# Three unread products of x and the weights between TensorE's eighth projection and the rotary tables, in an attention layer on eight cores

## The chip, the cores and the metric

The kernel runs on one Trainium2 chip, as one program on all 8 of its cores. Cores 0 to 3 are on one die, 4 to 7 on the other. The metric is the device time in microseconds of the slowest core. The cores exchange nothing: each has all of x and the weights, and computes 256 of the 2048 queries.

## The reference

x is 1 x 2048 x 128 in f32, with 16 heads of 64. Cut to what matters:

```
q, k, v = split(x @ qkv_w.T)                     # 16 heads of 64
q, k    = rope(q, c, s), rope(k, c, s)           # c, s = cos, sin of pos * rope_freqs
kb      = -p * log1p(a * |pos_k - pos_q|)        # p, a per head
attn    = softmax(q @ k.T / 8 + kb)
x       = layernorm(x + (attn @ v) @ out_w.T)
x       = layernorm(x + x @ sign(weight).T)
```

## The kernel before, in words

Each engine has its own instruction stream, written out by hand, and the streams meet in semaphores. Heads go in pairs (8 pairs, 128 columns of weights each), the core's 256 queries in two tiles of 128, the keys in four chunks of 512.

**The opening.** ScalarE's and SyncE's queues load positions, weights and x; the key chunks of x come into `xT` in four DMAs. VectorE works out the rotary angles and ScalarE their sines in `prob` (used as scratch), VectorE the cosines from the sine of half the angle. TensorE meanwhile does the projections of the first pair, plain and with swapped halves: the list `OPENING` is the first eight projections (Q, QR, then K and KR of key chunks 0, 1 and 2), then nine table jobs, then K and KR of chunk 3. A table job multiplies a 0/1 matrix `sel` by the rows of cosines or sines, and so spreads them over the partitions; TC and TS (line 367) use 32 rows of the array and 512 columns, TQ (lines 362 and 363) uses 128 rows and 2 x 256 columns. Each job has a PSUM bank of its own (`opening_banks`: the four of `sc_ps`, three `g_ps` and `o_ps`, then again from the first), and ScalarE empties the banks in the order of the jobs, counting `proj_out` up (`empty`). A job from the ninth on waits until the job before it in its bank has been emptied. Ahead of the first table job TensorE also waits for `sel_in`, `sel_done`, `cosines` and `sines`. ScalarE works out the sines (lines 681 to 686) between its fourth and its fifth emptying. VectorE then rotates the first pair's keys (lines 517 to 520).

**The fill and the loop.** `FILL` and `LAST_FILL` hold the projections that stand ahead of the loop, with the first score steps (`score`, line 385) between them. The loop has 32 steps; in each TensorE transposes probabilities (line 400), projects for later pairs (lines 352, 356), computes scores for four steps ahead (line 385) and multiplies by the values (line 415), in the order of `loop_order`. VectorE adds the distance bias and finds the maxima (line 537), ScalarE does the exponentials (line 697), GpSimd rotates the later pairs (lines 331 to 335), and SyncE's queue brings the rows of biases (`toe`). An f32 product shows in the trace as two matmul records, called halves below.

Of the kernel before, what the change touches and what calls it, by code (L numbers as in the profile page):

```python
# [23 lines left out]
W = S // 4  # L24
# [74 lines left out]
def layer(nc, a):  # L99
    with ExitStack() as ctx:  # L100
        def sb(name, shape, dt=F32):
            return ctx.enter_context(nc.sbuf_tensor(name + "_t", shape, dt))

        def psum(name, shape):
            return ctx.enter_context(nc.psum_tensor(name, shape, F32))

        def sem(name):
            return ctx.enter_context(nc.semaphore(name))

        xT = sb("xT", [P, S])  # L110
# [25 lines left out]
        sc_ps = psum("sc_ps", [P, 4, BANK])  # L136
# [9 lines left out]
        w_first = raw[2][:].rearrange("p a b -> p (a b)")[:, 0:4 * P].rearrange("p (n c) -> p n c", n=4)  # L146
# [25 lines left out]
        proj_done, proj_out = sem("proj_done"), sem("proj_out")  # L172
# [165 lines left out]
        def _(pe):  # L338
# [88 lines left out]
            for job in OPENING:  # L427
                if job[0] == "K":
                    pe.wait_ge(xT_in[job[2]], 16)
                if job == TABLES[0]:  # L430
                    pe.wait_ge(sel_in, 64)
                    pe.wait_ge(sel_done, 2)
                    pe.wait_ge(cosines, 6)
                    pe.wait_ge(sines, 6)
                project(job)
# [350 lines left out]
```

## Time and profile before

| what | us |
|---|---|
| median of 3 runs | 300.85 (300.75 to 301.26) |
| the profiled execution's own time | 300.51 |
| its span, slowest core (6) | 298.7 |
| its span, fastest core (0) | 291.5 |
| TensorE busy in the span of core 6 | 277.4 (93%) |
| VectorE, ScalarE, GpSimd busy | 161.1, 153.6, 114.1 |

A span runs from the first to the last instruction of a core; the time of an execution is a little longer than the slowest core's span. PE is TensorE's matmuls, PEld its weight loads, DVE VectorE, ACT ScalarE and POOL GpSimd. PEclk is TensorE's granted clock as a share of 2.4 GHz, as a mean over a stretch; in the records it is either 1.00 (2.4 GHz) or 0.50 (1.2 GHz). No clock below 1.00 is recorded ahead of a core's first rise, so the duration of the products tells of the time before it. A line of the timeline merges instructions of one form: start, time, engine, line, what they write and read, how many, and in brackets the idle time of the engine ahead of them with what ended it. L and a number is a line of the kernel.

### The profile page before, as it was taken

The numbers are of one execution on the slowest core, as the hardware profiler recorded it, in microseconds if no ns is written. First come the engines' busy times: TensorE is split into PE (matmuls) and PEld (weight loads), VectorE is DVE, ScalarE is ACT, GpSimd is POOL, SyncE is SP. The second block draws the span as 40 slices with busy tenths as digits, with TensorE's granted clock in tenths as the row PEclk, the third lists the DMA queues.
The fourth block names the chain that finished last, engine by engine and source line by source line (L and its number), as shares of the span: only waits on it lengthen the run. The fifth ranks groups of instructions, "written<-read, shape, count | busy, mean of one in ns | idle before, by whom it ended". The sixth has DMA issues, their size and how long they took to land.

```text
span 298.7 us, 5598 instructions; the slowest of 8 cores (291.5 to 298.7 us)
## 1 busy us (share of the span) xinstructions
PE 277.4 (93%) x2204; PEld 189.6 (63%) x2204; DVE 161.1 (54%) x338; ACT 153.6 (51%) x235; POOL 114.1 (38%) x52
## 2 busy tenths in 40 slices
PE   0969999999999999999999999999999999999972
PEld 0423466677676676667676767666677777667861
DVE  4728634345455454455554555445455667767443
ACT  1475656855454455555453554555544444555531
POOL 0400019999929073462719090816455000000000
PEclk9975899999999999999999999999999999999995
DMA  4599668569037410763049303742077000000000
GB/s 127 187 156 246 154 140 215 183 161 297 3 79 212 144 26 20 136 226 81 0 97 283 82 0 81 210 119 53 2 162 227 0 2 0 3 3 0 2 0 18
DMA packets 13146, 30.90 MB, mean 103 GB/s; under 512 B 2752, under 2 KB 6208, under 8 KB 13120
## 3 DMA queue, kind: packets, MB, share of 16 engines
q1 hardware_dynamic: 12112, 28.81, 37.1%
q10 hardware_dynamic: 1008, 1.74, 1.8%
q8 instruction: 17, 0.28, 0.4%
q14 instruction: 9, 0.07, 0.1%
HBM read 22.01 MB, written 0.28 MB: 75 GB/s over the span
## 4 chain that ended last, share of the span: by engine, by line
PE 72%; DVE 11%; issue 10%; DMA 3%; ACT 2%; DVEq 1%; SPq 0%; POOL 0%
PE sc_ps L385 17%; PE g_ps L400 16%; PE o_ps L415 12%; PE g_ps L356 11%; PE g_ps L352 10%; DVE prob_t L537 5%; DVE y_t L580 3%; DMA p_c_t<-bias_p 3%; PE g_ps L422 2%; PE g_ps L367 1%; PE sc_ps L367 1%; DVEq L579 0%; PE g_ps L349 0%; ACT L677 0%; PE sc_ps L476 0%
## 5 line engine op out<-in xcount | busy, mean ns | idle before, releaser
L537 DVE CUSTOM_DVE_ANT_0 prob_t<-sc_ps,toe_t 128x1024 f32<-128x1024 f32 x64 | 77.1, 1223 | 69.6 <-PE sc_ps L385 51.2
L704 ACT ACTIVATE pT_t<-g_ps 128x512 f32<-128x512 f32 x64 | 34.7, 595 | 98.0 <-PE g_ps L400 98.0
L331 POOL TENSOR_TENSOR raw_t<-raw_t,rope_t_t 128x1152 f32<-128x1152 f32 x14 | 36.9, 2633 | 101.8 <-DMA rot_t<-raw_t 101.8
L415 PEld LDWEIGHTS o_ps<-pT_t,v_t 128*64 128x64 f32 x1024 | 55.2, 137 | 22.2 <-issue 21.9
L400 PE MATMUL g_ps<-ident_t,prob_t 128*128 128x128 f32 x512 | 67.4, 277 | 0.6 <-DVE y_t L580 0.6
L556 DVE COPY pT_t<-g_ps 128x512 f32<-128x512 f32 x64 | 41.2, 686 | 44.1 <-PE g_ps L400 44.1
L385 PE MATMUL sc_ps<-raw_t 64*128 64x512 f32 x256 | 64.0, 618 | 0.1
L697 ACT ACTIVATE prob_t<-prob_t,neg_max_t 128x2048 f32<-128x2048 f32 x32 | 63.9, 1996 | 0.0
L415 PE MATMUL o_ps<-pT_t,v_t 128*64 128x128 f32 x1024 | 63.0, 276 | 0.0
L400 PEld LDWEIGHTS g_ps<-ident_t,prob_t 128*128 128x128 f32 x512 | 56.1, 141 | 7.3 <-issue 5.7
L385 PEld LDWEIGHTS sc_ps<-raw_t 64*128 64x128 f32 x256 | 22.3, 188 | 30.2 <-issue 26.6
L356 PE MATMUL g_ps<-wv_t,xT_t 128*128 128x128 f32 x256 | 34.7, 281 | 3.5 <-DVE y_t L580 3.5
L335 POOL TENSOR_TENSOR raw_t<-raw_t,rot_t 128x1152 f32<-128x1152 f32 x14 | 36.9, 2634 | 1.1
L332 POOL TENSOR_TENSOR rot_t<-rot_t,rope_t_t 128x1152 f32<-128x1152 f32 x14 | 36.9, 2636 | 0.0
L356 PEld LDWEIGHTS g_ps<-wv_t,xT_t 128*128 128x128 f32 x256 | 30.8, 191 | 8.9 <-DVE y_t L580 6.1
L352 PE MATMUL g_ps<-xT_t,wk_t 128*128 128x512 f32 x56 | 29.3, 623 | 0.0
L647 ACT ACTIVATE v_t<-g_ps 128x512 f32<-128x512 f32 x32 | 18.9, 597 | 17.6 <-PE g_ps L356 17.6
L671 ACT ACTIVATE raw_t<-g_ps 128x512 f32<-128x512 f32 x31 | 18.3, 589 | 2.9 <-PE g_ps L352 2.9
L352 PEld LDWEIGHTS g_ps<-xT_t,wk_t 128*128 128x128 f32 x56 | 8.9, 188 | 4.2 <-issue 2.4
L580 DVE SCALAR_TENSOR_TENSOR y_t<-g_ps,inv_sum_t,y_t 128x128 f32<-128x128 f32 x32 | 10.9, 342 | 0.7 <-PE g_ps L422 0.2
L422 PE MATMUL g_ps<-wo_t,o_sb_t 128*128 128x256 f32 x32 | 10.1, 396 | 0.4 <-DVE o_sb_t L563 0.4
L349 PE MATMUL sc_ps<-xqT_t,raw_t 128*128 128x256 f32 x4 | 2.0, 666 | 7.0 <-DMA xqT_t<-xqT 7.0
(93 smaller groups left out, 124.2 us busy)
## 6 DMA issues: line engine op xcount, KB each, us to landing
toe_t<-rows SPq DMA_DIRECT2D x16, 576.0 KB, 8.2
toe_t<-rows SPq DMA_DIRECT2D x16, 512.0 KB, 9.1
rot_t<-raw_t SPq DMA_DIRECT2D x56, 144.0 KB, 2.6
xT_t<-xT ACTq DMA_DIRECT2D x4, 256.0 KB, 8.1
v_t<-wv SPq DMA_DIRECT2D x2, 256.0 KB, 4.7
wo_t<-wo SPq DMA_DIRECT2D x2, 256.0 KB, 13.8
wk_t<-wkT SPq DMA_DIRECT2D x1, 384.0 KB, 14.0
wq_t<-wqT SPq DMA_DIRECT2D x1, 384.0 KB, 14.2
```

The source lines that it names most:

```text
L331: nc.gpsimd.tensor_tensor(r, r, half_of(cos_t, half), ALU.mult).then_inc(pool_step, 1)
L332: nc.gpsimd.tensor_tensor(t, t, half_of(sin_t, half), ALU.mult).then_inc(pool_step, 1)
L335: nc.gpsimd.tensor_tensor(r, r, t, ALU.add).then_inc(k_added, 1)
L352: mm = nc.tensor.matmul(bank, w, xT[:, W * job[2]:W * job[2] + W], start=True, stop=True)
L356: mm = nc.tensor.matmul(bank[:, P * i:P * i + P], xT[:, P * b:P * b + P], wv[:, P * job[1]:P * job[1] + P], start=True, stop=True)
L385: mm = nc.tensor.matmul(sc_ps[:, 2 * h + c], k[rows, qt, HALF:HK], k[rows, half, W * c:W * c + W], start=True, stop=True)
L400: mm = nc.tensor.transpose(tile[:, b, h, :], prob[u % 2][h][:, k0:k0 + P], ident[:])
L415: mm = nc.tensor.matmul(o_ps[D * h:D * h + D, 0:P], v_sb[pair % V_RING][:, n, D * h:D * h + D], pT[:, t % PT_RING, b, h, :], start=(n == 0 ...
L537: vec.tensor_tensor_reduce(prob[u % 2][h][:, HALF * half:HALF * half + HALF], sc_ps[:, 2 * h:2 * h + 2].rearrange("p a b -> p (a b)"), toe ...
L556: vec.tensor_copy(pT[:, t % PT_RING].rearrange("p b h q -> p (b h q)"), general(("T", t))[:]).then_inc(copied[1], 1)
L697: sca.activation(prob[u % 2][h], prob[u % 2][h], ACT.Exp, bias=neg_max[:, u % 2, h:h + 1], scale=-1.0, accum_out=row_sum[:, u % RING, h:h ...
L704: sca.activation(pT[:, t % PT_RING].rearrange("p b h q -> p (b h q)"), general(("T", t))[:], ACT.Copy).then_inc(copied[0], 1)
```

## The change

TensorE gets one wait and three products between the eighth projection of `OPENING` and the waits of the first table job. The wait is for four emptied banks; by then the fourth bank of `sc_ps`, where the three products go one over the other, is free. They multiply the first weights (128x128) by the first key chunk of x (128x512) and nobody reads them; the first table job to use the bank overwrites it. No other engine has a new instruction, and no semaphore counts them.

```diff
                 if job == TABLES[0]:
+
+                    pe.wait_ge(proj_out, 4)
+                    for _ in range(3):
+                        nc.tensor.matmul(sc_ps[:, 3], w_first[:, 0], xT[:, 0:W], start=True, stop=True)
                     pe.wait_ge(sel_in, 64)
                     pe.wait_ge(sel_done, 2)
```

On TensorE, at the end of the first eight projections, the order of the instructions with their waits differs so (xT_in are the landings of x's chunks; L352 is a projection of keys, L367 a table job):

```order
 L352 MATMUL g_ps<-xT_t,raw_t 128x512 [waits xT_in2]
 L352 MATMUL o_ps<-xT_t,raw_t 128x512
+L434 MATMUL sc_ps<-xT_t,raw_t 128x512 [waits proj_out]
+L434 MATMUL sc_ps<-xT_t,raw_t 128x512 x2
 L367 MATMUL sc_ps<-prob_t,sel_t 128x512 [waits sines,cosines,proj_out,sel_done,sel_in]
 L367 MATMUL sc_ps<-prob_t,sel_sin_t 128x512 [waits proj_out]
```

The three products stand ahead of the first table job's waits; everything else keeps its place.

## Rows read from the trace of the kernel before

**Rows 1.** Spans of all cores and their mean granted clock.

```profile
core 0: 291.5 us, clock 0.992
core 1: 297.4 us, clock 0.976
core 2: 292.5 us, clock 0.993
core 3: 298.5 us, clock 0.971
core 4: 296.5 us, clock 0.970
core 5: 291.7 us, clock 0.994
core 6: 298.7 us, clock 0.965
core 7: 295.9 us, clock 0.976
```

**Rows 2.** Busy time by engine in stretches: core 6, then core 0.

```profile
core 6: us, PE busy (x) PEld busy (x) DVE busy (x) ACT busy (x) POOL busy (x), PEclk, DMA share, GB/s
...
20.00:30.00 10.00, 10.00 (x21) 3.79 (x18) 6.14 (x9) 5.35 (x10) 0.00 (x0) 0.50 0.89 221
...
60.00:280.00 220.00, 215.90 (x1905) 153.87 (x1906) 121.80 (x255) 114.11 (x165) 93.87 (x36) 1.00 0.34 92
...
20.00:30.00 10.00, 10.00 (x38) 4.92 (x39) 9.32 (x13) 8.62 (x16) 0.00 (x0) 1.00 1.00 269
60.00:280.00 220.00, 215.92 (x1911) 154.42 (x1908) 121.70 (x257) 113.54 (x164) 87.61 (x34) 1.00 0.28 87
```

**Rows 3.** Timeline of TensorE: first table products, cores 0 to 7 in order.

```profile
17.92 1.13 PE L367 MATMUL sc_ps<-prob_t,sel_t 32*128 32x512 f32 x4 [0.80 <-DVE prob_t L510]
19.11 1.18 PE L367 MATMUL sc_ps<-prob_t,sel_t 32*128 32x512 f32 x4 [2.10 <-ACT raw_t L671]
18.93 1.13 PE L367 MATMUL sc_ps<-prob_t,sel_t 32*128 32x512 f32 x4 [0.78 <-DVE prob_t L510]
18.82 2.08 PE L367 MATMUL sc_ps<-prob_t,sel_t 32*128 32x512 f32 x4 [3.16 <-ACT raw_t L671]
17.69 1.13 PE L367 MATMUL sc_ps<-prob_t,sel_t 32*128 32x512 f32 x4 [1.29 <-DVE prob_t L510]
18.14 1.13 PE L367 MATMUL sc_ps<-prob_t,sel_t 32*128 32x512 f32 x4 [0.44 <-DVE prob_t L510]
18.22 1.89 PE L367 MATMUL sc_ps<-prob_t,sel_t 32*128 32x512 f32 x4 [2.42 <-DVE prob_t L510]
17.64 1.13 PE L367 MATMUL sc_ps<-prob_t,sel_t 32*128 32x512 f32 x4 [1.67 <-DVE prob_t L510]
```

**Rows 4.** Timeline of ScalarE: the fourth emptying, core 6, then core 2.

```profile
14.68 0.61 ACT L671 ACTIVATE rot_t<-sc_ps 128x512 f32<-128x512 f32 x1
...
15.38 0.61 ACT L671 ACTIVATE rot_t<-sc_ps 128x512 f32<-128x512 f32 x1
```

**Rows 5.** Timeline of TensorE: two rows of core 0, two of 6, one of 2.

```profile
28.32 3.68 PE L352 MATMUL g_ps<-xT_t,wk_t 128*128 128x512 f32 x8
31.84 1.05 PE L356 MATMUL g_ps<-wv_t,xT_t 128*128 128x128 f32 x8
...
27.48 3.78 PE L352 MATMUL g_ps<-xT_t,raw_t 128*128 128x512 f32 x4
31.19 2.43 PE L385 MATMUL sc_ps<-raw_t 64*128 64x512 f32 x8
...
17.12 1.02 PE L352 MATMUL o_ps<-xT_t,raw_t 128*128 128x512 f32 x2
```

**Rows 6.** Busy time by engine around the fall: core 6, then core 4.

```profile
18.20:20.00 1.80, 1.78 (x6) 0.93 (x8) 0.00 (x0) 1.25 (x3) 0.00 (x0) 0.57 1.12 146
...
18.20:20.00 1.80, 1.80 (x9) 0.72 (x6) 0.00 (x0) 1.46 (x4) 0.00 (x0) 0.84 1.16 179
```

## The prediction

> **What bounds the kernel now.** I read the spans of the cores first [rows 1], because the time is that of the slowest core. The eight cores run the same program and have the same work, yet three of them (0, 2 and 5) need 291.5 to 292.5 us and the other five 295.9 to 298.7 us; the mean granted clock splits them the same way, 0.992 to 0.994 against 0.965 to 0.976. The stretches by engine come next [rows 2]. Between 60 and 280 us TensorE is busy for 215.90 of 220 us on core 6 and 215.92 on core 0, with a granted clock of 1.00 on both: TensorE is the bound there, and the cores do not differ. Between 20 and 30 us they do. Core 6 has a granted clock of 0.50 (1.2 GHz), core 0 of 1.00 (2.4 GHz), and TensorE is busy for the whole 10 us on both, so the lower clock is paid in full.
>
> The order of time on TensorE shows what came before [rows 3]. These are the first table products (L367) of cores 0 to 7, with TensorE's idle time ahead of them. It is 0.80, 0.78 and 0.44 us on cores 0, 2 and 5, which keep the clock, and 2.10, 3.16, 1.29, 2.42 and 1.67 us on cores 1, 3, 4, 6 and 7, which lose it. The tables wait for the sines of ScalarE and the cosines of VectorE. From the start of these rows to the end of the span [rows 1] the cores that keep the clock need 291.5 - 17.92 = 273.6, 292.5 - 18.93 = 273.6 and 291.7 - 18.14 = 273.6 us. The others need 297.4 - 19.11 = 278.3, 298.5 - 18.82 = 279.7, 296.5 - 17.69 = 278.8, 298.7 - 18.22 = 280.5 and 295.9 - 17.64 = 278.3 us. So the lost clock costs 4.7 to 6.9 us, and 273.6 us is remarkably fixed: on the three cores TensorE has no further wait in the opening, and what its loop waits for is the same on all cores.
>
> **What the change adds.** It removes nothing and moves nothing. It adds one wait (proj_out at 4) and three products of 128x512 at L434, unread, on TensorE alone; there is no DMA, no semaphore count and no work on another engine.
>
> The wait. ScalarE's fourth emptying ends at 14.68 + 0.61 = 15.29 us on core 6 and at 15.38 + 0.61 = 15.99 us on core 2 [rows 4]. The eighth product ends at 18.22 - 2.42 = 15.80 us on core 6 and at 18.93 - 0.78 = 18.15 us on core 2 [rows 3]. The wait is over first, by 0.5 us on the tightest core, and costs 0. Queued behind it are the three products and the tables; if ScalarE were later by more than that, the tables would move by the same amount.
>
> The products. At the full clock eight halves of such products (each 128x512 product in f32 shows as two matmul records) take from 28.32 to 31.84 us on core 0 [rows 5], 0.44 us per half. Six halves are 6 x 0.44 = 2.64 us. At the low clock four halves take from 27.48 to 31.19 us on core 6 [rows 5], 0.93 us each, and six would be 5.6 us. The trace has no unread product, and none into a bank just emptied; the bounds are 0 (TensorE would idle anyway) and 5.6 us (all at the low clock). I take 2.64 us, because the last two halves of the eighth product run at the full clock where it matters: 1.02 us for x2 on core 2 [rows 5], not 1.9.
>
> Where they lie. Ends of matmuls are modelled: on core 2 the last pair starts at 17.12 us [rows 5] and the next product could start at 17.12 + 2 x 0.44 = 18.00 us, 0.15 us ahead of the shown end. So the fillers end 2.64 - 0.15 = 2.5 us behind the shown end of the eighth product, and the table products start at the later of that and their present start:
> core 0: 17.12 + 2.5 = 19.6 instead of 17.92 (1.7 later); core 1: 19.5 instead of 19.11; core 2: 20.65 instead of 18.93 (1.7 later); core 3: 18.82, unchanged (fillers end at 18.2); core 4: 18.9 instead of 17.69; core 5: 20.2 instead of 18.14 (2.1 later); core 6: 18.3 instead of 18.22; core 7: 18.5 instead of 17.64.
> On the slow cores the idle time covers the fillers almost wholly; on the three fast ones it covers 0.4 to 0.8 us and the rest is on the path.
>
> **The sum.** If every core keeps the clock, each ends 273.6 us after its table products start. Core 2 is then the last, at 20.65 + 273.6 = 294.2 us; core 5 follows with 293.8, core 6 ends at 291.9. The profiled execution took 300.5 us with a span of 298.7 us, so 1.8 us lie around the span: 294.2 + 1.8 = **296.0 us**, 4.5 us less than its own 300.5. That execution stands 0.3 us under the median of the runs, 300.85; I put 0.1 us of that on top, since the last core varies from run to run, and forecast 296.1 us. From the best core's side the change loses 1.7 us; from the slowest's it wins 4.5.
>
> **Does the clock hold?** This decides, and it is a second step, since the tables use only 32 rows of the array. Core 4 lost the clock after an idle of only 1.29 us [rows 3], so a short idle followed by such products can be enough. For holding: cores 0, 2 and 5 went through the very same tables behind idle times up to 0.80 us and kept 1.00 for the 10 us that follow [rows 2]. With the fillers every core but 3 has an idle of nearly 0 there, and core 3 18.82 - 18.2 = 0.6 us: all less than what cores 0 and 2 survived. Against holding: three cores of one execution are few, and the fall comes at different distances behind the idle (for 18.20 to 20.00 us core 6 shows a mean of 0.57, core 4, with the shorter idle, 0.84 [rows 6]), so the idle's length alone does not tell when it comes.
>
> The bank waits of the table stretch are a second source of short idles. Core 0 passes through them with 1.00 [rows 2]. The Trainium skill, TensorE: Matmul & The Clock Gate, section "A second HAM failure mode: psum-queue depth-cycling", says that short idles from cycling through PSUM banks can bring the clock down and up again. By that rule the fillers would not be enough and the time would be rival A's; core 0's row speaks against it.
>
> **Rivals.** A measurement of this kernel can tell about 0.2% (0.6 us) from no change.
> A: the clock falls all the same on the core that is furthest behind, because the sparse tables, not the idle, bring it down. Price: core 2 then needs 20.65 + 278.3 to 280.5 = 299.0 to 301.2 us, and with 1.8 us 300.8 to 303.0; the middle, 301.9 us, is **slower**. The change would then have put 1.7 us on that core for nothing. It decides as soon as one of cores 0, 2 or 5 falls. For it: nothing but the small number of cores. 0.07.
> B: it falls on one of the other cores only. Core 6: 18.3 + 280.5 + 1.8 = 300.6 us; core 3: 18.82 + 279.7 + 1.8 = 300.3; core 4: 18.9 + 278.8 + 1.8 = 299.5; core 7: 18.5 + 278.3 + 1.8 = 298.6; core 1: 19.5 + 278.3 + 1.8 = 299.6. Some 299.7 us, a little faster to unchanged. 0.07.
> C: on a core whose clock rises late, or whose ScalarE empties late, part of the fillers runs at 0.93 us a half. Up to three halves so: 3 x (0.93 - 0.44) = 1.5 us, 297.6 us. Against it, even on core 2, the last to be done, the last pair of halves runs in 1.02 us [rows 5], at the full clock. 0.06.
> D: another resource caps the five cores once TensorE comes earlier, say toeplitz rows or ScalarE. Half of the gain would go, some 298.3 us. Against it: three cores already run with the early tables and end in 273.6 us each, with different arrival times. 0.03.
> E: the products have no effect on the clock (what is unread or written twice does not matter to it). The five cores lose it as before, core 1 ends at 19.5 + 278.3, core 6 at 18.3 + 280.5 = 298.8, so 300.6 us, no change. 0.02.
>
> **The numbers.** The forecast has the rest, 0.75. Within it the slowest core depends on when the key chunks arrive and when the clock first rises: the eighth product ended between 15.66 and 18.15 us here, and the latest of eight may well lie 0.8 us earlier or later, so 295.3 to 296.9 us. With C and D and a part of B the range is 295.2 to 298.5 us; A (0.07), most of B (0.05), E (0.02) and the forecast's own tails (0.05) are outside, 0.19. Faster by over 0.2%: the forecast, C, D and two thirds of B, 0.75 + 0.06 + 0.03 + 0.05 = 0.89. Within 0.2%: E and a third of B, 0.04. Slower: A, 0.07.
>
> **What would show it.** Right: all eight cores with a granted clock of about 0.99 and spans of 291.9 to 294.3 us; 1.00 on every core for 20 to 30 us; six halves at L434 in about 2.6 us; the last core is one whose tables start late, no longer one with a long idle; span less table start 273.6 us on each. Wrong in the second step: a core with 0.50 for 20 to 30 us behind its fillers. Wrong in the sizes: fillers of over 0.5 us a half, or a distance other than 273.6 us.

## The result, and the profile after

The changed kernel takes 296.84 us (median), beside 301.06 us for the kernel before: a ratio of 0.9855, 95% interval 0.9832 to 0.9877. It is faster by 1.45%. Its profiled execution took 296.76 us with a slowest span of 294.9 us, so 1.8 us lie around the span, as before. In some executions of every kernel here, one of the first four of the changed kernel among them (316.81 us), pairs of neighbouring cores show a granted clock of 0.81, mostly for some 160 us and ending some 20 us later, and except in the last experiments, where this is the finding, such executions and cores are not compared.

Spans and mean granted clock of all cores after the change; they answer to [rows 1]:

```profile
core 0: 293.5 us, clock 0.988
core 1: 293.9 us, clock 0.987
core 2: 294.0 us, clock 0.988
core 3: 291.5 us, clock 0.994
core 4: 294.9 us, clock 0.990
core 5: 292.5 us, clock 0.987
core 6: 292.0 us, clock 0.988
core 7: 293.7 us, clock 0.990
```

No core is at 0.965 to 0.976 any more. The spread has shrunk from 7.2 to 3.4 us, and the slowest core, core 4, is one whose tables start late, not one that idled long. Busy time by engine on core 4, as in [rows 2]:

```profile
20.00:30.00 10.00, 10.00 (x36) 3.98 (x35) 6.43 (x10) 8.27 (x16) 0.00 (x0) 1.00 0.99 268
60.00:280.00 220.00, 215.91 (x1907) 154.51 (x1905) 122.44 (x259) 114.13 (x164) 90.18 (x35) 1.00 0.32 89
```

The 0.50 of core 6 before has become 1.00; the loop is unchanged to 0.01 us of TensorE's time. The order of time on TensorE of core 4, then two rows of core 7, which answer to [rows 3, 5]:

```profile
10.11 3.78 PE L352 MATMUL sc_ps<-xT_t,raw_t 128*128 128x512 f32 x4 [1.06 <-DMA xT_t<-xT]
13.68 3.77 PE L352 MATMUL g_ps<-xT_t,raw_t 128*128 128x512 f32 x6
17.30 1.02 PE L352 MATMUL o_ps<-xT_t,raw_t 128*128 128x512 f32 x2
18.15 2.74 PE L434 MATMUL sc_ps<-xT_t,raw_t 128*128 128x512 f32 x6
20.82 1.13 PE L367 MATMUL sc_ps<-prob_t,sel_t 32*128 32x512 f32 x4
...
16.32 2.84 PE L434 MATMUL sc_ps<-xT_t,raw_t 128*128 128x512 f32 x6 [0.20 <-ACT rot_t L675]
19.64 1.13 PE L367 MATMUL sc_ps<-prob_t,sel_t 32*128 32x512 f32 x4 [0.47 <-ACT raw_t L675]
```

On core 4 six halves at L434 take 20.82 - 18.15 = 2.67 us, and the tables follow with no idle. Core 7 waits twice, 0.20 us for ScalarE's fourth emptying (L675 after, L671 before) and 0.47 us for the sines, and keeps its clock. From the first table product to the end core 4 needs 294.9 - 20.82 = 274.1 us, not 273.6. The difference lies at the very end. Here are TensorE's last rows on core 3, which needs 291.5 - 17.84 = 273.7 us, then on core 4, and the stretch around them on core 4:

```profile
286.31 0.71 PE L480 MATMUL sc_ps<-rope_t_t 128*128 128x128 f32 x4 [0.17 <-ACT rope_t_t L737]
...
289.31 1.23 PE L480 MATMUL sc_ps<-rope_t_t 128*128 128x128 f32 x4
286.00:292.00 6.00, 1.94 (x7) 1.25 (x6) 3.63 (x17) 0.96 (x4) 0.00 (x0) 0.74 0.00 0
```

The last four halves take 1.23 us at 1.2 GHz on core 4 and 0.71 us at 2.4 GHz on core 3. The clock falls at the end of every core, where TensorE idles between the norms; after the change it does so ahead of L480 on seven of eight cores, before it ahead of the same line (L476 there) on two of eight, cores 4 and 6.

### The profile page after: what moved, and what is told of

Read it like the earlier page. It is cut to its first block, busy times and chain, and to the rows that moved or that the text cites. A ratio compares the mean times of both kernels' runs of the same rounds, so it can differ in the third digit from the quotient of the medians.

```text
span 294.9 us, 5610 instructions; the slowest of 8 cores (291.5 to 294.9 us)
## 1 busy us (share of the span) xinstructions
PE 275.3 (93%) x2210; PEld 189.5 (64%) x2210; DVE 160.8 (55%) x338; ACT 153.5 (52%) x235; POOL 114.2 (39%) x52
## 4 chain that ended last, share of the span: by engine, by line
PE 75%; DVE 10%; issue 10%; DMA 3%; DVEq 1%; ACTq 0%; ACT 0%
PE sc_ps L385 17%; PE g_ps L400 16%; PE o_ps L415 12%; PE g_ps L356 11%; PE g_ps L352 11%; DVE prob_t L541 5%; DVE y_t L584 3%; DMA xT_t<-xT 3%; PE g_ps L422 2%; PE sc_ps L352 1%; PE sc_ps L434 1%; PE g_ps L367 1%; PE sc_ps L367 1%; DVEq L583 0%; PE g_ps L349 0%
## 5 line engine op out<-in xcount | busy, mean ns | idle before, releaser
L352 PE MATMUL g_ps<-xT_t,wk_t 128*128 128x512 f32 x56 | 29.4, 623 | 0.0
L675 ACT ACTIVATE raw_t<-g_ps 128x512 f32<-128x512 f32 x31 | 18.3, 590 | 2.4 <-PE g_ps L352 2.4
L352 PEld LDWEIGHTS g_ps<-xT_t,wk_t 128*128 128x128 f32 x56 | 8.9, 188 | 4.2 <-issue 2.4
```

The source lines that it names most:

```text
L352: mm = nc.tensor.matmul(bank, w, xT[:, W * job[2]:W * job[2] + W], start=True, stop=True)
```

## The experiments

The table counts, in all executions of a kernel, the cores without a stretch at 0.81, and how many of them kept the clock through the opening (mean of 0.987 or more; those that fall have 0.96 to 0.977 and spans mostly 4 to 7 us longer). The kernel before is counted over the three sets of comparisons.

| unread products ahead of the tables | cores that kept the clock | time of the executions without such a stretch, us |
|---|---|---|
| none (before) | 59 of 420 | 299.5 to 303.1 |
| none, the wait alone | 1 of 24 | 301.3, 301.6 |
| one | 66 of 88 | 295.8 to 302.4, median 300.4 |
| two | 83 of 92 | 296.0 to 300.7, median 299.4 |
| three | 72 of 74 | 296.0 to 296.9 in six, 299.5 in two |
| six | 52 of 52 | 298.6 to 299.0 |
| three, of 32 rows | 17 of 70 | 301.5 to 302.4 |
| three, behind the waits | 40 of 78, 35 more fell briefly | 298.8 to 301.4 |

**The wait alone.**

```diff
                     pe.wait_ge(proj_out, 4)
-                    for _ in range(3):
-                        nc.tensor.matmul(sc_ps[:, 3], w_first[:, 0], xT[:, 0:W], start=True, stop=True)
```

> The three products are left out, their wait (proj_out at 4) stays. Theory (the products fill TensorE's idle time and so hold the clock): the time of the kernel before, 300.5 to 301.3 us, five or so cores at 0.50 for 20 to 30 us. Rival (the wait changes the order in which TensorE and ScalarE meet, and that gives the gain): 296 to 298 us.

Measured: 301.3 and 301.6 us, spans of 295.8 to 299.8 us in the profiled execution, 0.50 on all eight cores between 20 and 25 us. All eight cores fell where five or so were expected; the shortest idle ahead of the tables was 1.42 us here. The wait gives nothing; the products do.

**The products behind the waits.**

```diff
-                    for _ in range(3):
-                        nc.tensor.matmul(sc_ps[:, 3], w_first[:, 0], xT[:, 0:W], start=True, stop=True)
                     pe.wait_ge(sel_in, 64)
                     pe.wait_ge(sel_done, 2)
                     pe.wait_ge(cosines, 6)
                     pe.wait_ge(sines, 6)
+                    for _ in range(3):
+                        nc.tensor.matmul(sc_ps[:, 3], w_first[:, 0], xT[:, 0:W], start=True, stop=True)
```

> The same three products, but behind the waits for sines and cosines instead of ahead of them: as much work, and the idle time stays empty. Theory (filling the idle is what counts): the clock falls on the cores with long idle times, but dense products stand behind the fall and bring it back before or early in the tables; the slowest core starts its tables 2.6 to 5.6 us later than before and does the rest mostly at the full clock, 298 to 300 us. Rival (the amount of dense work counts, wherever it stands): no core falls, tables 2.6 us behind the sines, 18.9 + 2.6 + 274 + 1.8 = about 297 us. Rival (nothing but their own duration): 303 us.

Measured: 300.60 us, ratio to before 0.9973 (0.9943 to 1.0002). TensorE's rows and the granted clock of core 3:

```profile
18.22 5.46 PE L438 MATMUL sc_ps<-xT_t,raw_t 128*128 128x512 f32 x6 [3.41 <-DVE prob_t L514]
23.61 1.25 PE L367 MATMUL sc_ps<-prob_t,sel_t 32*128 32x512 f32 x4
...
20.00:22.00 2.00, 2.00 (x4) 0.91 (x3) 0.00 (x0) 0.00 (x0) 0.00 (x0) 0.50 1.07 141
23.60:30.00 6.40, 6.40 (x24) 3.06 (x24) 3.56 (x6) 4.54 (x9) 0.00 (x0) 0.98 0.93 292
```

Behind 3.41 us of idle the six halves run at 0.50 and take 5.4 us instead of 2.67, and then the tables run at 0.98. Dense work brings the clock back ahead of the tables, but costs on the path about what it saves. The 300.6 us lie 0.6 us above the theory's range, so its size was missed, though the clock came back as it said; neither rival's time (297 and 303 us) was met. So it matters that the same work stands ahead of the waits.

**Three products of 32 rows.**

```diff
-                        nc.tensor.matmul(sc_ps[:, 3], w_first[:, 0], xT[:, 0:W], start=True, stop=True)
+                        nc.tensor.matmul(sc_ps[:, 3], w_first[32:64, 0], xT[32:64, 0:W], start=True, stop=True)
```

> The three products use 32 rows of x and of the weights instead of 128, at the same duration of 0.44 us a half, so the idle time is filled by as many instructions for as long. Theory (what draws little of the array, as the tables, does not hold the clock as well): the clock falls on some cores, 299 to 302 us. Rival (only idle time counts): as the changed kernel, 296.8 us, all cores at 0.99.

Measured: ratio 1.0003 (0.9975 to 1.0031), 301.5 to 302.4 us. In the one execution whose trace was kept, all eight cores are at 0.81 in the loop, and cores 4 and 5 already from about 15 us. TensorE's rows on core 4 and its clock beside and behind them, then the clock of core 6:

```profile
15.11 2.91 PE L434 MATMUL sc_ps<-xT_t,raw_t 32*128 32x512 f32 x5
17.57 0.78 PE L367 MATMUL sc_ps<-prob_t,sel_t 32*128 32x512 f32 x1
17.85 0.69 PE L434 MATMUL sc_ps<-xT_t,raw_t 32*128 32x512 f32 x1
...
15.00:18.00 3.00, 3.00 (x8) 1.67 (x9) 1.96 (x6) 2.90 (x9) 0.16 (x1) 0.81 1.36 200
21.00:30.00 9.00, 9.00 (x18) 3.16 (x16) 5.95 (x9) 3.92 (x9) 0.00 (x0) 0.50 0.99 252
...
15.00:28.00 13.00, 13.00 (x45) 5.53 (x44) 9.24 (x17) 11.23 (x23) 0.29 (x1) 1.00 0.95 206
```

Core 4 has no idle row ahead of the tables, yet it is at 0.50 for 9 us; but it was at 0.81 while the unread products ran, and so was core 5, which fell as well. The other six cores went through the same products and tables at 1.00, as core 6, and came to 0.81 only near 29 us. So this trace does not show a core fall from 1.00, and the result rests on the counts: 53 of the 70 undisturbed cores fell, against 2 of 74 with three products of 128 rows. As many instructions, as long, use a quarter of the array and hold little. One thing else differs: they use other rows of the array than the first tables and overlap with them (a table product starts at 17.57 us, ahead of an unread one at 17.85). That the clock can be lost without any idle of TensorE is shown further down, by core 0 of e11_useful_two_tail.

**One, two, six products** (the range in the change's loop set to 1, 2, 6).

> One product instead of three. It fills 0.9 us of the idle time; by the idle times of the kernel before 1.2, 2.3, 0.4, 1.5 and 0.8 us are left on cores 1, 3, 4, 6 and 7. Theory: the cores with over 1 us left lose the clock, 299.5 to 300.8 us. Rival (one product is enough to hold it): all cores at 0.99, tables 1.7 us earlier than with three on the cores that come late, 295.1 us.

> Two products instead of three. Idle left on core 3 about 1.4 us, on core 6 0.7 us, nothing on the others. Theory: in most executions one core with a long idle still falls, 298 to 300 us, in some none, 295.9 us. Rival (two are enough): 295.9 us in all, 0.9 us under three.

> Six products instead of three. Theory (beyond the idle each product is on the path at 0.88 us): 3 x 0.88 = 2.6 us over the changed kernel, 299.4 us, all cores at full clock, first score product 2.6 us later on each. Rival (TensorE has slack in the opening, so some is absorbed): 297 to 298 us.

Medians of the undisturbed executions: one, 300.35 us, and 295.76 in the one of nine without a fallen core; two, 299.42 us, 296.0 to 296.5 in the four of eleven without. Six: 298.62, 298.64 and 299.01 us in the three undisturbed executions, 1.8 us over three products where 2.6 were expected; core by core the spans of the undisturbed have a median of 295.8 against 293.2 us, the full 2.6. So beyond the idle each product costs its duration, and each of the first ones makes a fall rarer. Two cores of the run with two products, core 6 and core 2, with idle and granted clock:

```profile
19.51 1.13 PE L367 MATMUL sc_ps<-prob_t,sel_t 32*128 32x512 f32 x4 [1.34 <-ACT raw_t L675]
20.00:30.00 10.00, 10.00 (x43) 4.77 (x40) 7.73 (x12) 8.84 (x17) 0.00 (x0) 1.00 0.97 219
...
17.01 1.99 PE L434 MATMUL sc_ps<-xT_t,raw_t 128*128 128x512 f32 x4 [1.00 <-ACT rot_t L675]
19.90 1.13 PE L367 MATMUL sc_ps<-prob_t,sel_t 32*128 32x512 f32 x4 [0.90 <-DVE prob_t L514]
20.00:30.00 10.00, 10.00 (x24) 3.79 (x24) 6.27 (x9) 6.50 (x13) 0.00 (x0) 0.62 0.98 200
```

Core 6 kept the clock behind 1.34 us, core 2 lost it behind 1.00 and 0.90 us, 1.90 in all. The first of these is the added wait: on core 2 ScalarE's fourth emptying ended 1.0 us behind the eighth product. With one product core 1 kept the clock behind 1.75 us. The rival that one or two are enough falls: the time is that of the worst of eight cores.

**Useful work instead.** K and KR of key chunk 3 move ahead of the tables.

```diff
-OPENING = FIRST[:8] + TABLES + FIRST[8:]
+OPENING = FIRST + TABLES
...
-                    pe.wait_ge(proj_out, 4)
-                    for _ in range(3):
-                        nc.tensor.matmul(sc_ps[:, 3], w_first[:, 0], xT[:, 0:W], start=True, stop=True)
```

> No unread products; K and KR of key chunk 3 move ahead of the nine table jobs, so 4 x 0.44 = 1.8 us of the idle time is filled with work that is needed anyway. Theory: the clock holds on most cores (idle left 1.4 us on a core like 3, 0.7 on one like 6), TensorE has 2.0 us less behind the tables, but ScalarE empties two more banks ahead of the tables and VectorE's rotation then sets the first score product; if no core falls 295.3 to 295.9 us, if one falls 298 to 300. Rival (the later rotation opens a new idle and the clock falls there on all cores): 300 to 303 us.

Measured: 298.58 us, ratio 0.9902 (0.9872 to 0.9931), against 0.9855 with the unread products; 41 of 44 cores lost the clock at least briefly. Core 0, in order of time:

```profile
18.88 0.66 PE L367 MATMUL sc_ps<-prob_t,sel_t 32*128 32x512 f32 x1 [0.36 <-DVE prob_t L511]
26.59 3.64 PE L385 MATMUL sc_ps<-raw_t 64*128 64x512 f32 x8 [1.52 <-DVE raw_t L521]
26.00:30.00 4.00, 3.41 (x8) 1.28 (x8) 3.93 (x7) 1.22 (x2) 0.00 (x0) 0.57 0.96 267
```

The tables now run at 1.00, but with K and KR of chunk 3 no longer behind them TensorE waits 1.52 us for VectorE's rotation ahead of the first scores, and the clock falls there: 3.64 us instead of 1.99 for the score step. Six of this execution's cores fall near this place; core 1 waits as long (1.51 us), keeps the clock and has the 1.99 us. The 298.6 us lie within the theory's range for a fall; that it would happen on nearly all cores was only the rival's, whose 300 to 303 us were not met.

**Products at the end.** The changed kernel, and three more unread products in the idle ahead of the last transposes.

```diff
             project_out(UNITS - 1)
+            for _ in range(3):
+                nc.tensor.matmul(o_ps[:], wk[:, P:2 * P], xT[:, 0:W], start=True, stop=True)
```

> The changed kernel, and three more unread products of 128x512 behind the last output projection, where TensorE idles 2.6 us ahead of the last transposes. Theory (most cores now lose the clock just ahead of the end, where the four halves of L480 take 1.23 instead of 0.71 us): the end runs at the full clock and the time falls by 0.5 us to 296.3. Rival (the products run over into the end): 296.8 to 297.3 us.

Measured: 296.34 us (295.4 to 296.4 us in four, 299.2 in one with a fallen core), ratio 0.9829 (0.9785 to 0.9874). The last rows of its slowest core, 5:

```profile
285.47 0.70 PE L422 MATMUL g_ps<-wo_t,o_sb_t 128*128 128x256 f32 x2 [0.39 <-DVE o_sb_t L569]
286.01 2.74 PE L474 MATMUL o_ps<-xT_t,wk_t 128*128 128x512 f32 x6
288.75 0.49 PE L479 MATMUL g_ps<-ident_t,rope_t_t 128*128 128x128 f32 x2
289.41 0.71 PE L482 MATMUL sc_ps<-rope_t_t 128*128 128x128 f32 x4 [0.17 <-ACT rope_t_t L739]
```

L482 is the changed kernel's L480: 0.71 us instead of 1.23 shows the cause of the missing 0.5 us. In the kernel's time the gain is of that size, but inside the interval.

**Useful work, the second idle filled too.** As above, with the first score step behind the two WV jobs; then with one and with two unread products ahead of the tables, and three at the end; and the changed kernel once more.

```diff
-                    pe.wait_ge(proj_out, 12)
-                    score(0)
...
                 for job in group:
+                    if job == ("Q", 1):
+                        pe.wait_ge(proj_out, 12)
+                        score(0)
```

> As e7_useful (K and KR of chunk 3 ahead of the tables, no unread products), and the first score step now stands behind the two WV jobs, which fill the idle ahead of it (1.5 us in e7_useful). Theory (in e7_useful the second, later idle ahead of the first score step brought the clock down on most cores): the late fall goes, only cores with over 1 us of idle ahead of the tables fall; 295.0 us if none does, 297 to 298.5 if one does, so faster than e7_useful. Rival (the tables themselves bring it down, whatever follows): 298.6 us as e7_useful.

> As e9_useful_wv, with one unread product behind K and KR of chunk 3 (six halves ahead of the tables, as in the changed kernel, but four of them useful) and three unread products ahead of the last transposes. Theory: the clock holds on all cores, tables start as in the changed kernel and have 2.0 us less of TensorE's work behind them, of which ScalarE's and VectorE's later rotation takes some: 294.5 to 295.5 us. Rival (the rotation by VectorE is the bound of the opening now): 296 to 297 us.

> As e10_useful_one_tail with two unread products instead of one ahead of the tables. Theory: 0.2 to 0.9 us more than e10_useful_one_tail where all cores hold the clock there, less where some still fall: 295.0 to 296.0 us.

> The changed kernel once more, beside the three above on the same chip. Theory: 296.8 us, nearly every core keeps the clock, spans 291 to 295 us. Rival (that every core held it was luck of few executions): a fall on one core in some executions, 298 to 301 us.

The three were meant to be the best version and are the slowest: medians over all executions of 318.06, 316.99 and 317.64 us, while the kernel before had 301.18 and the changed kernel 298.20 on the same chip. No theory on record had this. Cores of e9_useful_wv, and the stretches of its core 0:

```profile
core 0: 315.4 us, clock 0.894
core 1: 312.7 us, clock 0.896
core 2: 292.2 us, clock 0.988
...
34.00:40.00 6.00, 6.00 (x36) 4.30 (x34) 2.77 (x6) 2.04 (x5) 1.64 (x1) 0.81 0.87 202
60.00:180.00 120.00, 120.00 (x874) 85.42 (x870) 54.98 (x115) 53.65 (x79) 60.16 (x24) 0.81 0.38 105
220.00:280.00 60.00, 58.72 (x524) 41.99 (x525) 36.45 (x78) 31.65 (x44) 15.74 (x6) 1.00 0.18 50
```

From about 32 us to 195 us cores 0 and 1 are granted 0.81, a third level beside 1.00 and 0.50, and TensorE, without any idle left, ends 20 us late. It always takes two neighbouring cores (0 and 1, 2 and 3, 4 and 5, 6 and 7): 14 of 24 such pairs over the executions of e9_useful_wv, 21 of 32 with one and 20 of 28 with two products, but 4 of 64 with the change's three products (here, again, and with the end filled) and 10 of 220 in the kernel before; on this chip alone, 55 of 84 in the three kernels, 2 of 24 with the change and none of 44 before. The Trainium skill, TensorE: Matmul & The Clock Gate, section "Seeing it yourself", tells of a peak-current limit of 13/16 of the clock, which is 0.81, once three cores of a die run dense products, for the whole die. The level agrees with the 0.81 here; the extent does not, since two cores of a die had it while the other two of that die ran at 1.00. The undisturbed cores of the three kernels that kept the clock end at 290.4 to 295.2 us, so even without this the gain over the change would be small. The theory of the second idle is borne out in part: 11 of the 20 undisturbed cores of e9_useful_wv kept the clock, against 3 of 44 in e7_useful.

One core here answers what the products of 32 rows left open. Core 0 of e11_useful_two_tail, which comes to 0.81 only near 36 us, is busy without a break from 16 us on, through the dense products and the tables:

```profile
16.00:26.00 10.00, 10.00 (x31) 4.26 (x30) 5.58 (x12) 9.46 (x22) 0.21 (x1) 1.00 1.00 179
26.50:29.00 2.50, 2.50 (x9) 1.40 (x9) 2.46 (x4) 2.46 (x4) 0.00 (x0) 0.50 0.90 218
```

It falls from 1.00 to 0.50 with no idle ahead. So idle of TensorE is not needed for a fall. What stands before it are the nine table jobs, with transposes behind them instead of K and KR of chunk 3.

The changed kernel again: 295.97, 296.84 and 296.90 us in three undisturbed executions, 299.50 and 299.52 in two with one fallen core each; ratio to before 0.9881 (0.9833 to 0.9928). One of the two falls is in the kept trace, on core 3:

```profile
15.21 2.74 PE L434 MATMUL sc_ps<-xT_t,raw_t 128*128 128x512 f32 x6
18.79 1.13 PE L367 MATMUL sc_ps<-prob_t,sel_t 32*128 32x512 f32 x4 [0.85 <-ACT raw_t L675]
21.00:30.00 9.00, 9.00 (x18) 3.12 (x17) 6.27 (x9) 4.72 (x9) 0.00 (x0) 0.50 1.00 264
```

The three products ran at the full clock, but the sines came 0.85 us behind them. It is the only core of this execution with idle ahead of its tables, and the only one that fell.

## Why the prediction came out as it did

The forecast was 296.1 us, within 295.2 to 298.5, and 296.84 was measured. That no core fell in the first three undisturbed executions was in part luck: over all eight, two have a fallen core and 299.5 us, outside the range.

- **The clock is the difference between the cores, and the products hold it.** Shown: without them, with the wait alone, cores fall as before; with them 72 of 74 hold.
- **The wait costs nothing.** True of core 4, which sets the time; on core 7 it cost 0.20 us, inside an idle that the sines would have left anyway. The wait was not over first everywhere, though: with fewer products it cost 1.00 us on core 2 (two of them) and 0.82 us on core 3 (one).
- **2.64 us for six halves, and core 2 last at 20.65 us.** Measured 2.67 us, with the last core's tables at 20.82 us. It was core 4 this time, for the reason given: its first key chunk of x came late, with 1.06 us of idle ahead of its products, as core 2's did before (1.03 us).
- **273.6 us from the tables to the end.** This is the term that was mis-sized: 274.1 to 274.3 us on seven cores, 273.7 on core 3. The three cores it was taken from all ran L476 at the full clock; where the clock falls a little earlier at the end, L480 takes 1.23 us. Why it does so on more cores after the change stays open. With 0.5 us for that and 0.2 for the later start the sum 296.0 becomes 296.7, and the profiled execution took 296.76.
- **The clock holds on all cores (0.75), rivals A and B (0.07 each).** The outcome was right, the margin less so. The two executions at 299.5 us are rival B's 299.7 us, and they came more often than 0.07. The kept one fell behind 0.85 us of idle, where the prediction had at most 0.6. Rival A's mechanism, tables too sparse to hold the clock whatever the idle, is real where K and KR of chunk 3 no longer stand behind the tables (core 0 of e11_useful_two_tail); in the changed kernel no fall of that kind was seen.
- **Idle time as the measure.** I compared idle times as if they decided. Cores with 1.34 and 1.75 us kept the clock, one with 0.85 lost it, and one with none, behind the tables of e11_useful_two_tail, lost it too. More idle makes a fall likelier, but how little of the array worked around it counts as well. The comparison led to the right number, but for a narrower reason than the true one.

## What to carry to other kernels

Where a kernel's time is that of its slowest core, read the granted clock and span of every core: cores with equal work and unequal clocks are a gain that no averaged view shows. Filling TensorE's wait with unread products paid here where they were dense and stood ahead of the wait, and each one beyond the wait costs its own time; count the cores that hold over many executions, since one core of eight is enough to lose it. Useful work moved into the gap is no sure improvement: it can open another gap behind it, and here a reordered opening cost more clock than it saved.

## What the runs showed of the hardware that was not expected

- Products over 32 rows of the array count little for the granted clock: 17 of 70 cores kept it, against 72 of 74 with 128 rows for the same time. And a core can lose the clock with TensorE shown as busy throughout (core 0 of e11_useful_two_tail, 1.00 until 26 us, 0.50 from 26.5 us on, no idle from 16 us on).
- The clock of 0.81 comes to both cores of a neighbouring pair and stayed for some 160 to 164 us in the kept traces (from 32 to 195 us in e9_useful_wv), at a price of about 20 us. It began at 14.5 to 18.5 us on some pairs and at 28.5 to 36 us on others. Its frequency depends on the kernel, 55 of 84 pairs against none of 44 in the kernel before on the same chip. What in the reordered opening calls it up stays open; no run took the parts of that order apart with it in view, and whether six unread products in a row (6 of 32 pairs) are a milder case is not shown, since the wait alone had 4 of 16.
